# Four routed blocks of a run in three fp32r passes, on one Trainium2 core

## The chip, the cores and the metric

The kernel runs on one core of one Trainium2 chip. The metric is the device time in microseconds of one execution. The engines are called as in the profile: PE is TensorE, with PEld its weight loads, DVE is VectorE, ACT is ScalarE, POOL is GpSimd and SP is SyncE.

## What is computed

A macaron block over 8 sequences of 512 tokens with 128 channels: half a mixture-of-experts feed-forward (64 experts of width 32, the best 8 of each token, and two shared experts of width 256), then a state-space mixer, then the same feed-forward again with the same weights.

```python
def body(acc, p):
    W1, B1, W2, B2, e = p
    h = jax.nn.silu(xf @ W1 + B1) @ W2 + B2
    cw = jnp.sum(jnp.where(ti == e, tw, 0.0), axis=-1)
    return (acc + cw[:, None] * h, None)
...
x = x + 0.5 * _L0_ffn_ref(_layernorm(x, axis=-1), ...)
x = x + _L0_attn_ref(_layernorm(x, axis=-1), ...)
x = x + 0.5 * _L0_ffn_ref(_layernorm(x, axis=-1), ...)
```

All data are fp32. In the mixer each token's state is decayed by exp(dt * A), so sums of dt * A over the tokens of a tile are needed.

## The kernel before

**Runs and blocks.** A run is one feed-forward over one sequence of 512 tokens; there are 16 (`RUNS`). Hidden units are taken 128 at a time: 4 blocks hold the shared experts (k = 0 to 3), 16 hold four routed experts each (k = 4 to 19). So a run has 20 blocks and the program has 320 slots n, one block each. `order_of` deals the blocks over the places of a run: the shared ones at the places in `SHARED_AT[r % 3]`, the routed ones in order on the others. No expert is skipped; a token's weight for an expert that it didn't choose is zero.

**A block.** `up(n)` on PE is three fp32r products (L439 to L441), since weights and input are held as a rounded part and a rest (hi and lo). It fills one of three PSUM banks. ACT takes the silu (L629). For a routed block DVE multiplies with the gate rows, which a DMA has spread over the partitions, into `hidden` (L808). For a shared block from run 1 on ACT writes the silu twice, once rounded to fp32r (`h_hi`, L628), and DVE subtracts (`h_lo`, L815). `down(n)` adds into `acc_ps`: for a routed block one fp32 product (L466, which the profile shows as two records), for a split one three fp32r products (L457 to L459). A down comes `LAG` = 3 slots after its up, a split one `SPLIT_LAG` = 4. `up(n)` waits until the bank of block n-3 has been read, and the gating of n until row n-6 of `hidden` is free (`RING`).

**Order.** Every engine runs one program written out by slot. In slot n come the block, then steps of the mixer whose anchor is 31 + 30 b (`MT`, slots relative to it), then steps of the routers (`ROUTER`, relative to the run's start, by class: first, alone, or r % 3). An engine that waits holds all that is behind it in its own program. Steps that matter here: `stats` to `rstd` and `xn` normalise, `xnT` and `logits` are PE's, `peak` (DVE), `shifted` (POOL), `exp` (ACT), `top` and `rest` (DVE), `top_probs` and `cwq` (POOL), `cwT` transposes the weights on PE, ACT copies them (L664), and SP writes them to memory and reads them back spread out as gates (L371, L379).

**Sessions.** ACT must load another table of functions for exp. It does so twice for each of the 8 mixers: at slot 10 of the mixer for the softplus (L687, L693) and at slot 18 in `decays` (L696 to L706): load, exp of the sums of dt * A, exps of routers that are due, exps of four `seg` tiles as PE fills them, load the silu table again. In slots counted by 60, the second session is at slot 49 (place 9 of a class 2 run) and at slot 19 (place 19 of a class 0 run), four times each. After it come `tok` (ACT, L740), `cb_mask` and `mix` (DVE, L950, L953) and the product with `mix` on PE (L592). The sums themselves are three small fp32 products (L536), and the rows for `seg` are built by POOL (L1092, L1094) at `seg_rhs`.

**Start.** PE runs products on ones (L598) to keep busy before and between the first steps.

Of the kernel before, what the change touches and what calls it, by code (L numbers as in the profile page):

```python
# [47 lines left out]
RING = 6  # L48
# [133 lines left out]


SPLITS = [n for n in range(SLOTS) if is_split(n)]


def row_freed(s, n):

    if n < 0:
        return done(s["down_done"], -1)  # L190
    if is_split(n):
        return row_freed(s, n - RING)
    return done(s["down_done"], NTH_DOWN[n])
# [1028 lines left out]
```

## Time and profile before

| | |
|---|---|
| median of 3 runs | 714.82 us (714.24 to 715.13) |
| profiled execution | 716.01 us, its span 714.3 us |
| busy in the span | PE 695.5, PEld 491.7, DVE 481.9, ACT 500.5, POOL 266.9 us |
| instructions | 10278 |
| mean granted PE clock | 0.992 of the full level |

The profile is of one execution. Matmuls are pipelined and their ends are modelled, so the distance between the starts of two of them says more than their own duration. A time in brackets behind a row of a timeline is idle time of that engine before the instruction, with what ended it; idle time of an engine that is not the bottleneck costs nothing. L12 is line 12 of the kernel.

### The profile page before, as it was taken

The numbers are of one execution on the slowest core, as the hardware profiler recorded it, in microseconds if no ns is written. First come the engines' busy times: TensorE is split into PE (matmuls) and PEld (weight loads), VectorE is DVE, ScalarE is ACT, GpSimd is POOL, SyncE is SP. The second block draws the span as 40 slices with busy tenths as digits, with TensorE's granted clock in tenths as the row PEclk, the third lists the DMA queues.
The fourth block names the chain that finished last, engine by engine and source line by source line (L and its number), as shares of the span: only waits on it lengthen the run. The fifth ranks groups of instructions, "written<-read, shape, count | busy, mean of one in ns | idle before, by whom it ended". The sixth has DMA issues, their size and how long they took to land.

```text
span 714.3 us, 10278 instructions
## 1 busy us (share of the span) xinstructions
PE 695.5 (97%) x3084; PEld 491.7 (69%) x3084; DVE 481.9 (67%) x1255; ACT 500.5 (70%) x911; POOL 266.9 (37%) x459
## 2 busy tenths in 40 slices
PE   6999999999999999999999999999999999999997
PEld 5565766776677667766776777667767776776664
DVE  3365586679676866776768677776776787665543
ACT  4566886778756866787578668865886688455752
POOL 4221252527232544273416533543255254331200
PEclk9899999999999999999999999999999999999999
DMA  7444243223331323233323132332331424315352
GB/s 303 129 122 148 94 121 117 78 79 96 119 104 49 119 92 103 94 99 119 103 82 105 59 113 89 118 108 77 104 100 49 132 85 137 106 57 162 105 174 83
DMA packets 40646, 77.37 MB, mean 108 GB/s; under 512 B 4752, under 2 KB 4880, under 8 KB 40208
## 3 DMA queue, kind: packets, MB, share of 16 engines
q1 hardware_dynamic: 40304, 76.44, 33.4%
q8 instruction: 25, 0.41, 0.2%
q10 hardware_dynamic: 288, 0.29, 0.2%
q14 instruction: 29, 0.24, 0.1%
HBM read 72.51 MB, written 4.19 MB: 107 GB/s over the span
## 4 chain that ended last, share of the span: by engine, by line
PE 65%; ACT 16%; DVE 9%; issue 4%; POOL 4%; DMA 2%; DVEq 0%; SPq 0%; POOLq 0%; ACTq 0%
PE acc_ps L466 22%; PE up_ps L439 7%; PE up_ps L440 7%; PE up_ps L441 7%; ACT up_ps L629 4%; PE d_ps L592 3%; DVE hidden L808 3%; PE b_ps L419 2%; DVE gate_chan L916 2%; PE b_ps L488 1%; PE acc_ps L457 1%; PE acc_ps L458 1%; PE acc_ps L459 1%; ACT xn L634 1%; ACT gate_chan L729 1%
## 5 line engine op out<-in xcount | busy, mean ns | idle before, releaser
L629 ACT ACTIVATE up_ps<-up_ps,small 128x512 f32<-128x512 f32 x316 | 206.3, 658 | 129.1 <-PE up_ps L441 126.4
L466 PE MATMUL acc_ps<-hidden,w 128*128 128x512 f32 x520 | 266.6, 597 | 0.0
L808 DVE TENSOR_TENSOR hidden<-up_ps,gates 128x512 f32<-128x512 f32 x256 | 174.4, 687 | 133.8 <-ACT up_ps L629 104.8
L439 PE MATMUL up_ps<-xn_hi,w_hi 128*128 128x512 f32 x320 | 225.0, 703 | 3.4 <-ACT hidden L629 2.2
L440 PE MATMUL up_ps<-xn_lo,w_hi 128*128 128x512 f32 x320 | 126.6, 396 | 0.0
L441 PE MATMUL up_ps<-xn_hi,w_lo 128*128 128x512 f32 x320 | 126.3, 395 | 0.0
L439 PEld LDWEIGHTS up_ps<-xn_hi,w_hi 128*128 128x128 f32 x320 | 60.8, 190 | 65.4 <-issue 47.0
L466 PEld LDWEIGHTS acc_ps<-hidden,w 128*128 128x128 f32 x520 | 91.3, 191 | 18.4 <-issue 4.6
L440 PEld LDWEIGHTS up_ps<-xn_lo,w_hi 128*128 128x128 f32 x320 | 61.0, 190 | 59.3 <-issue 57.0
L441 PEld LDWEIGHTS up_ps<-xn_hi,w_lo 128*128 128x128 f32 x320 | 60.3, 188 | 14.5
L815 DVE TENSOR_TENSOR h_lo<-up_ps,h_hi 128x512 fp32r<-128x512 f32 x60 | 41.3, 689 | 34.4 <-ACT up_ps L629 29.7
L628 ACT ACTIVATE h_hi<-up_ps,small 128x512 fp32r<-128x512 f32 x60 | 41.3, 688 | 30.3 <-PE up_ps L441 29.3
L1121 POOL TENSOR_SCALAR mean_sq<-sum_sq 128x1 f32<-128x1 f32 x32 | 6.7, 211 | 118.8 <-ACT square L747 118.5
L1106 POOL TENSOR_TENSOR dx_after<-tok,dt_after 128x256 f32<-128x256 f32 x24 | 16.0, 666 | 64.5 <-ACT tok L740 64.5
L1058 POOL TENSOR_TENSOR xn_lo<-r_xT,xn_hi 128x512 fp32r<-128x512 f32 x16 | 20.4, 1276 | 42.2 <-ACT xn_hi L653 42.2
L592 PEld LDWEIGHTS d_ps<-dx,mix 128*128 128x128 f32 x256 | 33.3, 192 | 4.2 <-issue 2.7
L916 DVE SCALAR_TENSOR_TENSOR gate_chan<-d_ps,small,gate_chan 128x511 f32<-128x511 f32 (+2 forms) x48 | 35.6, 742 | 0.6
L592 PE MATMUL d_ps<-dx,mix 128*128 128x64 f32 x256 | 32.3, 269 | 1.2 <-DVE mix L953 1.2
L1092 POOL TENSOR_TENSOR seg_hi<-dA_hi,upto 128x512 fp32r<-128x512 f32 x32 | 33.3, 1042 | 0.0
L1094 POOL TENSOR_TENSOR seg_lo<-dA_lo,upto 128x512 fp32r<-128x512 f32 x32 | 33.3, 1042 | 0.0
L634 ACT ACTIVATE r_xn<-x_res,r_shift,r_rstd 128x128 f32<-128x128 f32 x64 | 26.4, 494 | 7.5 <-POOL r_shift L1049 7.4
L1042 POOL TENSOR_SCALAR r_var<-r_moments 128x4 f32<-128x4 f32 x16 | 3.1, 193 | 71.3 <-DVE r_moments L834 71.2
(199 smaller groups left out, 1249.1 us busy)
## 6 DMA issues: line engine op xcount, KB each, us to landing
gates<-gate_rows SPq DMA_DIRECT2D x256, 256.0 KB, 3.5
gate_rows<-weights SPq DMA_DIRECT2D x16, 128.0 KB, 2.3
out_x<-x_res SPq DMA_DIRECT2D x8, 256.0 KB, 3.6
x_res<-in_x SPq DMA_DIRECT2D x1, 1536.0 KB, 14.2
w<-in_w SPq DMA_DIRECT2D x1, 1280.0 KB, 10.6
gate_chan<-in_w SPq DMA_DIRECT2D x1, 1024.0 KB, 7.9
x_res<-in_x SPq DMA_DIRECT2D x2, 256.0 KB, 7.2
seg<-in_win SPq DMA_DIRECT2D x1, 386.0 KB, 11.0
```

Source lines behind the costliest of these rows:

```text
L439: nc.tensor.matmul(o, wh, m.xn_hi[:, r % 2, :], start=True, stop=False)
L440: nc.tensor.matmul(o, wh, m.xn_lo[:, r % 2, :], start=False, stop=False)
L441: nc.tensor.matmul(o, wl, m.xn_hi[:, r % 2, :], start=False, stop=True).then_inc(s["up_ready"], 1)
L466: nc.tensor.matmul(m.acc_ps[:, :], m.w2[:, w], m.hidden[:, n % RING, :], start=first, stop=last).then_inc(s["down_done"], 1)
L592: last = nc.tensor.matmul(d_ps[:, h * HD:(h + 1) * HD], m.mix[:, t % 2, h, :], m.dx[:, t % 2, h * HD:(h + 1) * HD], start=True, stop=True)
L628: nc.scalar.activation(m.h_hi[:, nth_split(n) % PART_RING, :], o, ACT.Silu, bias=bias)
L629: nc.scalar.activation(o if is_routed(n) or is_split(n) else m.hidden[:, n % RING, :], o, ACT.Silu, bias=bias).then_inc(s["silu_done"], 1)
L634: last = nc.scalar.activation(o[:, t, :], m.x[:, b, t * D:(t + 1) * D], ACT.Identity, bias=shift[:, t:t + 1], scale=rstd[:, t:t + 1])
L808: nc.vector.tensor_tensor(m.hidden[:, n % RING, :], m.up_ps[n % UP_BANKS][:, :], m.gates[:, g % GATE_RING, :], ALU.mult).then_inc(s["gated ...
L815: nc.vector.tensor_tensor(m.h_lo[:, i % PART_RING, :], m.up_ps[n % UP_BANKS][:, :], m.h_hi[:, i % PART_RING, :].bitcast(F32), ALU.subtract ...
L916: nc.vector.scalar_tensor_tensor(m.chan[:, c, back:], m.bank[bank][:, 0:SEQ - back], m.conv_w[:, c, TAPS - 1 - back:TAPS - back], m.chan[: ...
L1092: nc.gpsimd.tensor_tensor(m.seg_hi[:, i, :, :], m.dA_hi[:, t, :].bitcast(F32).unsqueeze(2).to_broadcast([P, NH, P]), upto, ALU.mult)
```

## The change

Routed blocks k = 6, 10, 17 and 18 (`SPLIT_ROUTED`) of runs 1 to 15 go down in three fp32r products, as the shared ones do. Their gated rows in `hidden` are rounded by ACT into `h_hi` and subtracted by POOL into `h_lo`, both one slot after the gating; POOL does so first in its slot, ACT after the slot's silu. PE's down of such a block waits for POOL. Their row of `hidden` is free when POOL has read it. Every split block now goes down 3 slots after its up. The weights for these four blocks are split at the start (ACT and DVE, one more instruction each per block).

Beside that: the mixer's sums are three fp32r products over both parts of dt * A, with the masks in fp32r, and DVE adds the two parts and frees the bank before ACT takes the exp; `RING` goes from 6 to 5; `cwq` has one buffer in place of two and waits for the transpose of the run before; 9 and 5 products on ones are put behind up(2) and up(3); and steps of the schedule move, the places of the shared blocks among them.

The copied blocks stand at places 3, 9, 17 and 18 of a class 0 run, 2, 8, 17 and 18 of a class 1 run, and 4, 8, 16 and 18 of a class 2 run.

```diff
+WARM_UPS = {2: 9, 3: 5}
-RING = 6
+RING = 5
...
-RT = dict(rows_out=0, ffn_y=23, ffn_yT=24, store=33)
+RT = dict(rows_out=0, ffn_y=23, ffn_yT=24, store=28)
 ROUTER = {
-    "first": dict(stats=-18, moments=-17, rstd=-17, xn=-17, xnT=-11, xn_hi=-11, logits=-11, peak=-7, shifted=-8,
-             exp=-4, top=-7, rest=-5, top_probs=-3, cwq=-3, cwT=3, rows_out=0),
-    "alone": dict(stats=-19, moments=-19, rstd=-16, xn=-16, xnT=-14, xn_hi=-10, logits=-12, peak=-11, shifted=-15,
-             exp=-9, top=-10, rest=-6, top_probs=-8, cwq=-8, cwT=-2),
-    0: dict(stats=-19, moments=-19, rstd=-17, xn=-16, xnT=-14, xn_hi=-7, logits=-13, peak=-12, shifted=-13, exp=-11,
-       top=-11, rest=-11, top_probs=-11, cwq=-4, cwT=-1),
-    1: dict(stats=-21, moments=-18, rstd=-18, xn=-15, xnT=-11, xn_hi=-11, logits=-10, peak=-10, shifted=-9, exp=-9,
-       top=-8, rest=-8, top_probs=-5, cwq=-4, cwT=-4),
-    2: dict(stats=-29, moments=-29, rstd=-27, xn=-27, xnT=-25, xn_hi=-16, logits=-23, peak=-23, shifted=-22,
-       exp=-21, top=-23, rest=-10, top_probs=-5, cwq=-5, cwT=-2),
+    "first": dict(stats=-19, moments=-17, rstd=-18, xn=-18, xnT=-11, xn_hi=-11, logits=-9, peak=-8, shifted=-8,
+             exp=-4, top=-8, rest=-3, top_probs=-1, cwq=1, cwT=3, rows_out=-3),
+    "alone": dict(stats=-19, moments=-18, rstd=-19, xn=-16, xnT=-14, xn_hi=-7, logits=-12, peak=-12, shifted=-13,
+             exp=-10, top=-9, rest=-8, top_probs=-11, cwq=-7, cwT=-3),
+    0: dict(stats=-19, moments=-18, rstd=-17, xn=-16, xnT=-14, xn_hi=-5, logits=-13, peak=-12, shifted=-12, exp=-11,
+       top=-11, rest=-11, top_probs=-12, cwq=-5, cwT=-1),
+    1: dict(stats=-17, moments=-15, rstd=-16, xn=-13, xnT=-11, xn_hi=-11, logits=-10, peak=-10, shifted=-8, exp=-9,
+       top=-9, rest=-7, top_probs=-5, cwq=-4, cwT=-4),
+    2: dict(stats=-29, moments=-29, rstd=-27, xn=-26, xnT=-25, xn_hi=-15, logits=-23, peak=-23, shifted=-23,
+       exp=-21, top=-20, rest=-9, top_probs=-8, cwq=-6, cwT=-3),
 }
...
-Z_AT, Z_BANK = [2, 4, 8, 7], "daac"
+Z_AT, Z_BANK = [2, 4, 8, 6], "daac"
...
-     taps=[1, 2, 2], conv_silu=4, seg_rhs=[14, 16, 16, 16], seg=[15, 18, 18, 19], decays=18, pre=20, mix=21,
-     main=23, y=23, state_dec=21, yT=27, rms=27, out=28)
...
-SHARED_AT = [[0, 4, 7, 9], [3, 7, 15, 16], [0, 4, 16, 17]]
+     taps=[1, 2, 2], conv_silu=4, seg_rhs=[13, 16, 16, 16], seg=[15, 18, 18, 19], decays=18, pre=20, mix=21,
+     main=23, y=23, state_dec=18, yT=27, rms=27, out=28)
...
+SHARED_AT = [[0, 5, 7, 12], [3, 7, 12, 16], [0, 3, 14, 17]]
...
-SPLIT_LAG = 4
-HI_AT = -2
-LO_AT = 0
+SPLIT_LAG = 3
+HI_AT = 1
+LO_AT = 1
+SPLIT_ROUTED = [6, 10, 17, 18]
...
-    return n >= BLOCKS and not is_routed(n)
...
+    return n >= BLOCKS and (not is_routed(n) or block_of(n) in SPLIT_ROUTED)
+
+
+def is_copied(n):
+
+    return is_split(n) and is_routed(n)
...
+            if is_copied(n):
+                pe.wait_ge(*done(s["h_lo_copied"], NTH_COPIED[n]))
+            else:
+                pe.wait_ge(*done(s["h_lo"], nth_shared(n) - SHARED))
...
-            pe.wait_ge(*done(s["dA"], b))
-            dA16 = m.dA[:, :, :].rearrange("p t h -> p (t h)")
-            for i, w in enumerate((m.upto, m.after, m.ones)):
-                last = nc.tensor.matmul(b_ps[:, i * TPB * NH:(i + 1) * TPB * NH], w[:, :], dA16,
+            pe.wait_ge(*done(s["dA_lo"], b))
+            if b == 0:
+                pe.wait_ge(*done(s["masks_r"], 0))
+            parts = m.dA_parts[:, :, :, :].rearrange("p u t h -> p (u t h)")
+            for i, w in enumerate((m.upto_r, m.after_r, m.ones_r)):
+                last = nc.tensor.matmul(b_ps[:, i * 2 * TPB * NH:(i + 1) * 2 * TPB * NH], w[:, :], parts,
                                         start=True, stop=True)
...
+    def h_hi(n):
+        act.wait_ge(*parts_freed(s, NTH_SPLIT[n]))
+        act.wait_ge(*done(s["gated"], nth_routed(n)))
+        nc.scalar.activation(m.h_hi[:, NTH_SPLIT[n] % PART_RING, :], m.hidden[:, n % RING, :], ACT.Copy
+                             ).then_inc(s["h_hi"], 1)
...
+        if rel == MT["sums"]:
+            dve.wait_ge(*done(s["b_ready"], nth_use("b", "sums", b)))
+            nc.vector.tensor_reduce(m.sums[:, :].rearrange("p (i c) -> p i c", i=3),
+                                    b_ps[:, 0:6 * TPB * NH].rearrange("p (i u c) -> p i c u", i=3, u=2), AX.X, ALU.add
+                                    ).then_inc(s["b_read"], 1)
...
+            if r:
+                pool.wait_ge(*done(s["b_ready"], nth_use("b", "cwT", r - 1)))
...
+    def h_lo(n):
+        i = NTH_SPLIT[n] % PART_RING
+        pool.wait_ge(*done(s["h_hi"], NTH_COPIED[n]))
+        nc.gpsimd.tensor_tensor(m.h_lo[:, i, :], m.hidden[:, n % RING, :], m.h_hi[:, i, :].bitcast(F32), ALU.subtract
+                                ).then_inc(s["h_lo_copied"], 1)
```

## Rows read from the trace of the kernel before

**Rows 1.** The page: span, busy shares, granted clock in 40 slices.

```profile
span 714.3 us, 10278 instructions
...
PE 695.5 (97%) x3084; PEld 491.7 (69%) x3084; DVE 481.9 (67%) x1255; ACT 500.5 (70%) x911; POOL 266.9 (37%) x459
...
PEclk9899999999999999999999999999999999999999
```

**Rows 2.** Timeline of PE: start us, us, engine, line, op, operands, count.

```profile
431.70 0.40 PE L457 MATMUL acc_ps<-h_hi,w_hi 128*128 128x512 f32 x1
...
432.17 0.39 PE L459 MATMUL acc_ps<-h_lo,w_hi 128*128 128x512 f32 x1
432.40 1.02 PE L466 MATMUL acc_ps<-hidden,w 128*128 128x512 f32 x2
432.86 0.80 PE L439 MATMUL up_ps<-xn_hi,w_hi 128*128 128x512 f32 x1
433.50 0.39 PE L440 MATMUL up_ps<-xn_lo,w_hi 128*128 128x512 f32 x1
...
433.95 0.29 PE L508 MATMUL a_ps<-wz_hi,xT_hi 128*128 128x260 f32 x1
```

**Rows 3.** Groups by line and shape: busy us, mean ns, idle before.

```profile
L457 PE MATMUL acc_ps<-h_hi,w_hi 128*128 128x512 f32 x60 | 24.5, 408 | 0.0
...
L1058 POOL TENSOR_TENSOR xn_lo<-r_xT,xn_hi 128x512 fp32r<-128x512 f32 x16 | 20.4, 1276 | 42.2 <-ACT xn_hi L653 42.2
...
L653 ACT ACTIVATE xn_hi<-r_xT 128x512 fp32r<-128x512 f32 x16 | 10.1, 629 | 0.6
...
L845 DVE TENSOR_REDUCE peak<-logits 128x4 f32<-128x256 f32 x16 | 6.6, 415 | 0.3
```

**Rows 4.** Timeline of PE around the sums of one mixer.

```profile
456.81 0.29 PE L536 MATMUL b_ps<-dA,upto 128*128 128x16 f32 x2
...
457.71 0.39 PE L549 MATMUL d_ps<-seg_lo,after_r 128*128 128x512 f32 x1
```

**Rows 5.** Timeline of ACT around a session at slot 19.

```profile
457.01 0.66 ACT L629 ACTIVATE up_ps<-up_ps,small 128x512 f32<-128x512 f32 x1 [0.35 <-PE up_ps L441]
457.69 1.28 ACT L696 ACT_TABLE_LOAD   x1
...
462.76 1.24 ACT L629 ACTIVATE up_ps<-up_ps,small 128x512 f32<-128x512 f32 x2
```

**Rows 6.** Timeline of PE and its weight loads in that stretch.

```profile
460.04 0.19 PEld L547 LDWEIGHTS c_ps<-seg_hi,after_r 128*128 128x128 f32 x1 [0.35 <-ACT seg L704]
...
467.43 1.08 PE L592 MATMUL d_ps<-dx,mix 128*128 128x64 f32 x8 [0.31 <-DVE mix L953]
```

**Rows 7.** Timelines of ACT and PE around a session at slot 49.

```profile
250.13 0.59 ACT L704 ACTIVATE seg<-c_ps 128x512 f32<-128x512 f32 x1
...
251.07 0.39 PE L547 MATMUL c_ps<-seg_hi,after_r 128*128 128x512 f32 x1
```

**Rows 8.** Timeline of runs 0 and 1: where they wait.

```profile
20.55 1.09 PE L419 MATMUL b_ps<-ident,cwq 128*128 128x128 f32 x4 [1.24 <-POOL cwq L1073]
...
56.53 0.69 DVE L808 TENSOR_TENSOR hidden<-up_ps,gates 128x512 f32<-128x512 f32 x1 [3.77 <-DMA gates<-gate_rows]
...
57.27 0.50 PE L439 MATMUL up_ps<-xn_hi,w_hi 128*128 128x512 f32 x1 [0.50 <-DVE hidden L808]
```

**Rows 9.** Timeline of the end: last up, last downs, last silu.

```profile
705.74 0.40 PE L441 MATMUL up_ps<-xn_hi,w_lo 128*128 128x512 f32 x1
705.98 3.60 PE L466 MATMUL acc_ps<-hidden,w 128*128 128x512 f32 x8
706.18 0.66 ACT L629 ACTIVATE up_ps<-up_ps,small 128x512 f32<-128x512 f32 x1 [0.89 <-PE up_ps L441]
```

**Rows 10.** Timeline of DVE: one operation beside POOL's work, and alone.

```profile
465.86 0.70 DVE L950 TENSOR_TENSOR cb_mask<-tok,upto 128x128 f32<-128x128 f32 x1
...
474.91 0.29 DVE L950 TENSOR_TENSOR cb_mask<-tok,upto 128x128 f32<-128x128 f32 x1
```

More of the change, by code:

```diff
@@ L184 @@
 SPLITS = [n for n in range(SLOTS) if is_split(n)]
+NTH_SPLIT = {n: i for i, n in enumerate(SPLITS)}
+COPIED = [n for n in SPLITS if is_copied(n)]
+NTH_COPIED = {n: i for i, n in enumerate(COPIED)}
+SPLIT_BLOCKS = [*range(SHARED), *SPLIT_ROUTED]
 def row_freed(s, n):
@@ L363 @@
     "neg_abs", "exp_na", "ln_u", "u", "u_inv", "u_fix", "ln1p", "dt", "dA", "dt_after",
-    "dA_hi", "dA_lo", "after_r", "seg_rhs", "z_silu", "dx", "dx_after", "skip", "cb_mask", "mix", "state", "y_sum", "yg", "state_dec",
+    "dA_hi", "dA_lo", "masks_r", "sums", "seg_rhs", "z_silu", "dx", "dx_after", "skip", "cb_mask", "mix", "state", "y_sum", "yg", "state_dec",
     "sum_sq", "mean_sq", "inv_rms", "mixed"]
@@ L433, in up @@
             elif is_split(back):
-                pe.wait_ge(*done(s["h_lo"], nth_split(back)))
+                pe.wait_ge(*done(s["h_lo"], nth_shared(back) - SHARED))
             else:
@@ L493, in router @@
             pe.wait_ge(*done(s["cwq"], r))
-            transposed(b_ps, [m.cwq[:, r % 2, t, :, :].rearrange("p u e -> p (u e)") for t in range(TPB)],
+            transposed(b_ps, [m.cwq[:, t, :, :].rearrange("p u e -> p (u e)") for t in range(TPB)],
                        s["b_ready"])
@@ L626, in block @@
         bias = m.small[:, C_B1 + block_of(n):C_B1 + block_of(n) + 1]
-        if is_split(n):
-            nc.scalar.activation(m.h_hi[:, nth_split(n) % PART_RING, :], o, ACT.Silu, bias=bias)
+        if is_split(n) and not is_routed(n):
+            nc.scalar.activation(m.h_hi[:, NTH_SPLIT[n] % PART_RING, :], o, ACT.Silu, bias=bias)
         nc.scalar.activation(o if is_routed(n) or is_split(n) else m.hidden[:, n % RING, :], o, ACT.Silu, bias=bias
@@ L696, in decays @@
         nc.scalar.preload_act_table(ACT.Exp)
-        act.wait_ge(*done(s["b_ready"], nth_use("b", "sums", b)))
-        nc.scalar.activation(m.decay[:, :, :, :].rearrange("p i t h -> p (i t h)"),
-                             b_ps[:, 0:3 * TPB * NH], ACT.Exp).then_inc(s["b_read"], 1)
+        act.wait_ge(*done(s["b_read"], nth_use("b", "sums", b)))
+        nc.scalar.activation(m.decay[:, :, :, :].rearrange("p i t h -> p (i t h)"), m.sums[:, :], ACT.Exp
+                             ).then_inc(s["sums"], 1)
         session_exps(anchor(b) + MT["decays"])
@@ L754, in w1_hi @@
         nc.scalar.activation(m.w1_hi[:, w], m.w1_raw[:, w], ACT.Copy).then_inc(s["w1_hi"], 1)
+    def h_hi(n):
+        act.wait_ge(*parts_freed(s, NTH_SPLIT[n]))
+        act.wait_ge(*done(s["gated"], nth_routed(n)))
+        nc.scalar.activation(m.h_hi[:, NTH_SPLIT[n] % PART_RING, :], m.hidden[:, n % RING, :], ACT.Copy
+                             ).then_inc(s["h_hi"], 1)
     def w2_hi():
         act.wait_ge(s["w2_in"], 16)
-        nc.scalar.activation(m.w2_hi[:, :], m.w2[:, 0:SHARED * P], ACT.Copy).then_inc(s["w2_hi"], 1)
+        nc.scalar.activation(m.w2_hi[:, 0:SHARED * P], m.w2[:, 0:SHARED * P], ACT.Copy).then_inc(s["w2_hi"], 1)
+        for i, k in enumerate(SPLIT_ROUTED):
+            last = nc.scalar.activation(m.w2_hi[:, (SHARED + i) * P:(SHARED + i + 1) * P], m.w2[:, k * P:(k + 1) * P],
+                                        ACT.Copy)
+        last.then_inc(s["w2_hi"], 1)
     def b2_hi():
@@ L765, in win_hi @@
         act.wait_ge(s["consts"], 4)
-        nc.scalar.activation(m.after_r[:, :], m.after[:, :], ACT.Copy).then_inc(s["after_r"], 1)
+        for o, mask in ((m.upto_r, m.upto), (m.ones_r, m.ones), (m.after_r, m.after)):
+            last = nc.scalar.activation(o[:, :], mask[:, :], ACT.Copy)
+        last.then_inc(s["masks_r"], 1)
         act.wait_ge(s["win_in"], 16)
@@ L1014, in vector_program @@
             gated(n)
-        if 0 <= n < SLOTS and is_split(n):
+        if 0 <= n < SLOTS and is_split(n) and not is_copied(n):
             h_lo(n)
@@ L1020, in vector_program @@
         if n == WT["w2_lo"]:
[L1021 to L1023 removed]
+            dve.wait_ge(*done(s["w2_hi"], 1))
+            nc.vector.tensor_tensor(m.w2_lo[:, 0:SHARED * P], m.w2[:, 0:SHARED * P],
+                                    m.w2_hi[:, 0:SHARED * P].bitcast(F32), ALU.subtract)
+            for i, k in enumerate(SPLIT_ROUTED):
+                o = slice((SHARED + i) * P, (SHARED + i + 1) * P)
+                last = nc.vector.tensor_tensor(m.w2_lo[:, o], m.w2[:, k * P:(k + 1) * P], m.w2_hi[:, o].bitcast(F32),
+                                               ALU.subtract)
+            last.then_inc(s["w2_lo"], 1)
         if n == WT["b2_lo"]:
@@ L1142, in pool_program @@
     for n in range(-LEAD, SLOTS + TAIL):
+        if n - LO_AT in NTH_COPIED:
+            h_lo(n - LO_AT)
         for b, rel in mixers_at(n):
```

40 lines of the change are left out of this document (21 added, 19 removed).

## The prediction

> **What bounds the kernel now.** I read the page first: span, busy shares, granted clock [rows 1]. The reader is to see that TensorE (PE) is busy 97% of the span and that its clock is at the full level in all but the second of 40 slices (0.8). A busy share could hide pipelining, so I looked next at when PE's instructions start, in a crowded stretch [rows 2]. Starts follow each other with no hole: the first of three passes of a shared block's down at 431.70, the last at 432.17, the next instruction at 432.40, so 0.70 us for the block. The fp32 down of a routed block starts at 432.40; the up that follows it starts its second pass at 433.50 and the next work at 433.95. The pair takes 1.55 us. An up alone is three passes of the same kind, 0.70 us, so the fp32 down costs 0.85 to 0.86 us. PE is the bound nearly everywhere, and its rate is what the change buys. I then looked for the places where PE does wait, since an engine with more work can only cost there: the two ScalarE (ACT) sessions [rows 5 to 7], the gates of runs 0 and 1 [rows 8], the end [rows 9]. A slot (one block) is 714.3 / 320 = 2.2 us on average and 1.56 us where there is only an up and a down.
>
> **The change, part by part.** The sum is made against the profiled execution's own 716.0 us (span 714.3, and 1.7 outside it). The median of the runs is 714.8, 1.2 lower, and the change in us is carried over to it.
>
> *Downs.* Runs 1 to 15 have four copied blocks each, 60 in all. Each goes from 0.86 to 0.70 us [rows 2]: 60 x 0.16 = **-9.5 us**, if PE stays the bound. Bounds: 0 where another engine sets the pace, -9.5 where PE does.
>
> *Mixer sums.* Three fp32 products of 16 columns become three fp32r ones of 32 columns. Before, from the start of the first (456.81) to the second pass of what follows (457.71) is 0.90 us; one ordinary pass of that is 0.23, so the sums cost 0.67 [rows 4]. The trace has no fp32r pass of 32 columns. Upper bound: three of the 512-column passes, 0.70, no gain. Lower: nothing, a gain of 0.67. The columns are one sixteenth of 512 and a weight load remains, so I take 0.27, 8 x 0.4 = **-3.2 us** (0 to -5.4). VectorE (DVE) adds eight reductions; ACT loads its table for 1.28 us at that moment [rows 5], which hides a reduction of 96 numbers. Without that cover each would cost up to the 0.42 us of the nearest reduction, which reads 256 numbers [rows 3].
>
> *What feeds the copied downs.* ACT gets 60 copies of 0.63 us (nearest row: the same shape for xn_hi) and GpSimd (POOL) 60 subtractions of 1.28 us (nearest row: xn_lo) [rows 3]: 38 and 77 us of work. Both have room on average (500 and 267 of 714 us busy), so their cost is nothing where slack covers it. It is the whole duration where it stands in a chain on which PE waits. The copy waits for the gating by DVE, and behind it in ACT's queue stand the mixer and router steps of that slot, the session among them.
>
> *The session at slot 19 of a class 0 run.* Blocks 17 and 18 are copied, so two copies stand ahead of the table load. ACT waited 0.35 us in this stretch [rows 5], which takes part of one; the session starts about 0.8 us late. Its length is fixed: 457.69 to the next activation at 462.76. PE already waits for it twice, for a seg tile (0.35) and for the mix (0.31) [rows 6]. So in this stretch PE follows ACT. What PE saves there (sums 0.4, two downs 0.3) is lost and the lateness comes on top: 0.7 + 0.8 = 1.5 us, in four runs: **+6.0 us** (0 to +8). In favour of less: the step `top` of the following router, which held the gating of block 18 behind the session's exp, leaves this slot.
>
> *The session at slot 9 of a class 2 run.* One copy ahead of it (block at place 8), 0.63 us. PE's fourth seg product comes at 251.07; its bank is freed by the first seg exp, 250.13 with 0.59 us, 250.7 [rows 7]. With 0.6 later for ACT and 0.4 earlier for PE that is a wait of about 0.6: 4 x 0.6 = **+2.4 us** (0 to +4.5, the upper end where POOL's segment products, pushed back by a subtraction, hold the router's exp too).
>
> *Elsewhere in steady state.* From the start of the last pass of up(n+1) to silu 0.44 us, silu 0.66 [rows 9], copy 0.63, subtraction 1.28 [rows 3], with two hand-overs of about 0.07: 3.15 us. In plain slots PE comes to down(n) after the rest of that pass (0.23), a down, a whole slot and an up: 0.23 + 0.86 + 1.56 + 0.70 = 3.35 us. Slack is 0.20, less 0.16 for each neighbour that is split as well. I take **+0.8 us** in all (0 to +9, below).
>
> *RING 6 to 5, one copy of cwq.* The row of n-5 goes down at slot n-2 at the latest; the gating of n needs it two slots later. `cwq` waits for the transpose of the run before, 20 slots back. Nothing, unless POOL is more than a slot late.
>
> *Start.* `cwT` of runs 1 and 2 moves a slot (1.56 us) forward. DVE waited 3.77 us for run 1's gates and PE followed it (57.27, with 0.50 of idle time in its row, and again one slot on) [rows 8]: **-1.5 us** (0 to -1.7). The 14 warm-up products fill PE's holes before 20.55 [rows 8]. The half-level stretch there could vanish, but PE then runs into run 0's gates, which its faster pace hardly moves. The weights' preparation adds four copies of 0.3 us on ACT and as many subtractions on DVE before a session in slot 10. I take 0 for both together (-2 to +3).
>
> *End.* Blocks 17 and 18 of the last run are copied. Last silu at 706.18, copy of 318 about 706.8, subtraction 707.5 to 708.8, its down to 709.5, the last down to 710.4. Before, the last four downs run from 705.98 without a hole, 4 x 0.85 to 709.4 [rows 9]: **+1.0 us** (+0.3 to +1.3).
>
> *A rule against the row.* DVE's cb_mask took 0.70 us beside POOL and 0.29 us alone [rows 10]; the gating (one input from PSUM) shows no such split. The Trainium skill, "SBUF — State Buffer", "Who interferes with whom", says that VectorE with two SBUF inputs and a GpSimd instruction that reads SBUF exclude each other for a whole instruction. By that rule the trace agrees, and each h_lo could hold a mixer product by up to 1.28 us. In the sum I put nothing for it.
>
> **Sum:** -9.5 - 3.2 + 6.0 + 2.4 + 0.8 - 1.5 + 1.0 = **-4.0 us**, so 712.0 for a profiled execution and **710.8 us** as the median.
>
> **Rivals.** *All of it arrives.* The moved steps (`top`, `shifted`, segment products a slot earlier) keep both sessions on time; only PE counts: -9.5 - 3.2 - 1.5 + 1.0 = -13.2, **701.6 us**. For it: ACT is free 30% of the time. Against it: the sessions' length and their two waits are in the trace.
>
> *The copied chain is late everywhere (slower).* Place: PE before the first pass of a copied down. The slack of 0.20 us is my arithmetic from different stretches. If POOL's queue or the copy's place behind silu(n+1) makes the chain late by x at each of 60 blocks, the time is 710.8 + 60x. It decides at x = 0.07 us (no gain) and at 0.12 us gives **718.0**. For it: POOL stands in 6 us of segment products just then. Against it: in the mixer stretches a slot is well over 1.56 us.
>
> *Port contention.* If the subtraction meets cb_mask or mix in the eight session stretches, each meeting adds 0.4 to 1.3 us: 8 x 0.6 = 5, **715.6**, no change. It is the page's rule as a mechanism of this kernel.
>
> *The clock falls again at the start.* If PE, faster up to slot 7, waits for run 0's gates and gets a half-level stretch later, that costs up to the 3.4 us that half of a 6.8 us stretch is: **714.2**, no change.
>
> *The passes are no faster.* 0.70 against 0.86 stands in the trace; I give this 2%.
>
> **How the numbers follow.** Forecast 0.43, all arrives 0.25, late chain 0.12, contention 0.06, clock 0.07, passes 0.02; 0.05 is left for none of these. A measurement of this kernel can tell about 0.2% from no change: 713.4 and 716.2 are the bounds. Faster: 0.43 + 0.25 and a part of contention, clock and the rest, 0.74. Slower: the late chain and a little of the rest, 0.14. Same: 0.12. The range reaches down to 703.0, nearly to the full gain, and up to 716.5, to the first part of the late chain.
>
> **What would show it.** Right: L466 has 400 rows, the three split passes 120 each, 0.70 us from start to start; the session's table load in class 0 runs comes 0.8 us later after its silu(18); PE's wait for mix grows from 0.31 to about 1 us; eight sums of about 0.3 us; the last down of 318 starts after a hole of over 1 us. Wrong: PE waits on h_lo in most of the 60 blocks (the slower rival), or no wait in the session stretches at all (the full gain), or a second half-level stretch after 27 us.

## The result: 2.1% slower, and the profile after

| | before | after |
|---|---|---|
| median | 714.75 us (4 runs) | 730.16 us (729.46 to 730.24) |
| ratio to before, 95% interval | | 1.0212 [1.0199, 1.0224] |
| span of the profiled execution | 714.3 us | 728.4 us |

The forecast was 710.8 us in a range of 703.0 to 716.5. It missed by 19 us and had the wrong sign. The page of the changed kernel, for [rows 1] to [rows 3]; in a group the numbers behind the bar are busy us, mean ns, idle time before it:

```profile
span 728.4 us, 10604 instructions
PE 690.5 (95%) x3148; PEld 500.7 (69%) x3148; DVE 488.1 (67%) x1267; ACT 530.0 (73%) x977; POOL 345.7 (47%) x519
PEclk8999999999999999999999999999999999999999
L481 PE MATMUL acc_ps<-hidden,w 128*128 128x512 f32 x400 | 204.0, 594 | 0.0
L1175 POOL TENSOR_TENSOR h_lo<-hidden,h_hi 128x512 fp32r<-128x512 f32 x60 | 78.7, 1315 | 72.3 <-ACT h_hi L778 71.3
L472 PE MATMUL acc_ps<-h_hi,w_hi 128*128 128x512 f32 x120 | 53.3, 444 | 1.9 <-POOL h_lo L1175 1.9
L778 ACT ACTIVATE h_hi<-hidden 128x512 fp32r<-128x512 f32 x60 | 37.5, 624 | 0.5 <-PE acc_ps L474 0.4
```

The change did what it says: 120 split downs, 400 rows of fp32 downs, 60 copies of 0.62 us, 60 subtractions of 1.3 us. PE is busy 5 us less in a span 14 us longer. ACT has 30 us more and POOL 79 us more. The clock is at the full level from the second slice on. So the time is in PE's waits. The view of waits of the changed kernel (engine, line waited for, us in total, times, longest):

```profile
PE b_ps L430 <- ACT r_xn L653: 10.9, 5, 4.2
PEld c_ps L564 <- ACT seg L723: 10.3, 8, 1.3
PE c_ps L564 <- ACT seg L723: 6.8, 8, 0.9
PEld acc_ps L472 <- POOL h_lo L1175: 4.8, 9, 1.1
PE d_ps L609 <- DVE mix L991: 2.5, 4, 0.6
POOL state_dec L1160 <- DVE state L998: 19.8, 8, 4.5
```

The same view of before:

```profile
PE b_ps L419 <- ACT r_xn L634: 3.3, 1, 3.3
PEld c_ps L547 <- ACT seg L704: 1.4, 4, 0.4
PE d_ps L592 <- DVE mix L953: 1.2, 4, 0.3
```

One wait for r_xn is at the start in both kernels; the other four are new, and the waits for seg and mix have grown. Of the 60 copied blocks only nine show a wait for h_lo, on the weight loads (PEld); on the products themselves (PE) it is six, 1.9 us in all. The session at slot 19, in the timelines of ACT and PE (start us, us, engine, line; in brackets the idle time before), for [rows 4] to [rows 6]:

```profile
323.28 0.65 ACT L648 ACTIVATE up_ps<-up_ps,small 128x512 f32<-128x512 f32 x1
323.85 0.63 ACT L778 ACTIVATE h_hi<-hidden 128x512 fp32r<-128x512 f32 x1
324.50 1.28 ACT L715 ACT_TABLE_LOAD   x1
...
329.60 1.24 ACT L648 ACTIVATE up_ps<-up_ps,small 128x512 f32<-128x512 f32 x2
```

```profile
323.01 0.18 PE L553 MATMUL b_ps<-dA_parts,upto_r 128*128 128x32 f32 x1
...
323.58 0.39 PE L566 MATMUL d_ps<-seg_lo,after_r 128*128 128x512 f32 x1
...
325.60 0.40 PE L452 MATMUL up_ps<-xn_hi,w_lo 128*128 128x512 f32 x1
326.88 0.50 PE L564 MATMUL c_ps<-seg_hi,after_r 128*128 128x512 f32 x1 [0.88 <-ACT seg L723]
...
327.45 0.39 PE L472 MATMUL acc_ps<-h_hi,w_hi 128*128 128x512 f32 x1
...
328.15 0.39 PE L450 MATMUL up_ps<-xn_hi,w_hi 128*128 128x512 f32 x1
...
334.28 0.74 PE L609 MATMUL d_ps<-dx,mix 128*128 128x64 f32 x5 [0.62 <-DVE mix L991]
```

The copy stands between silu and table load: from the start of the one to the start of the other are 1.22 us, 0.68 before. The session itself is as long as it was, 5.10 us from its first load to the next silu, 5.07 before. The split down takes 0.70 us (327.45 to 328.15). From the last pass of the up to the segment product are 1.28 us (325.60 to 326.88) where an undisturbed pass is 0.23. The wait for mix is 0.62, from 0.31. A new hole, in the timeline of PE and then of ACT, at the transposes of r_xn for a class 2 run:

```profile
312.04 0.39 PE L452 MATMUL up_ps<-xn_hi,w_lo 128*128 128x512 f32 x1
314.09 0.63 PE L430 MATMUL b_ps<-ident,r_xn 128*128 128x128 f32 x4 [1.66 <-ACT r_xn L653]
```

```profile
311.62 0.81 ACT L748 ACTIVATE gate_chan<-a_ps,small 128x512 f32<-128x512 f32 x1
312.29 1.66 ACT L653 ACTIVATE r_xn<-x_res,r_shift,r_rstd 128x128 f32<-128x128 f32 x4
```

The prediction didn't look here: `xn` of a class 2 run moved from 27 to 26 slots ahead of it, into a slot in which the mixer's eviction (L748) stands ahead of it on ACT, while PE's `xnT` stayed at 25.

The end, for [rows 9], in PE's timeline; and the start, for [rows 8]: one wait of PE for the gating is left, in run 0, and the one at 57.27 for run 1 is gone.

```profile
28.90 0.50 PE L450 MATMUL up_ps<-xn_hi,w_hi 128*128 128x512 f32 x1 [1.25 <-DVE hidden L841]
...
720.34 0.50 PE L472 MATMUL acc_ps<-h_hi,w_hi 128*128 128x512 f32 x1 [0.23 <-POOL h_lo L1175]
...
721.91 0.50 PE L472 MATMUL acc_ps<-h_hi,w_hi 128*128 128x512 f32 x1 [0.60 <-POOL h_lo L1175]
```

### The profile page after: what moved, and what is told of

Its sections match the earlier page's. It is cut to its first block and busy times, and to the rows that moved or that the text cites. A ratio compares the mean times of both kernels' runs of the same rounds, so it can differ in the third digit from the quotient of the medians.

```text
span 728.4 us, 10604 instructions
## 1 busy us (share of the span) xinstructions
PE 690.5 (95%) x3148; PEld 500.7 (69%) x3148; DVE 488.1 (67%) x1267; ACT 530.0 (73%) x977; POOL 345.7 (47%) x519
## 5 line engine op out<-in xcount | busy, mean ns | idle before, releaser
L481 PE MATMUL acc_ps<-hidden,w 128*128 128x512 f32 x400 | 204.0, 594 | 0.0
L450 PE MATMUL up_ps<-xn_hi,w_hi 128*128 128x512 f32 x320 | 198.8, 621 | 1.7 <-DVE hidden L841 1.2
L1175 POOL TENSOR_TENSOR h_lo<-hidden,h_hi 128x512 fp32r<-128x512 f32 x60 | 78.7, 1315 | 72.3 <-ACT h_hi L778 71.3
L481 PEld LDWEIGHTS acc_ps<-hidden,w 128*128 128x128 f32 x400 | 70.4, 189 | 14.2 <-issue 1.9
L452 PEld LDWEIGHTS up_ps<-xn_hi,w_lo 128*128 128x128 f32 x320 | 60.1, 188 | 14.3
L472 PE MATMUL acc_ps<-h_hi,w_hi 128*128 128x512 f32 x120 | 53.3, 444 | 1.9 <-POOL h_lo L1175 1.9
L473 PE MATMUL acc_ps<-h_hi,w_lo 128*128 128x512 f32 x120 | 47.5, 396 | 0.0
L474 PE MATMUL acc_ps<-h_lo,w_hi 128*128 128x512 f32 x120 | 47.5, 396 | 0.0
L778 ACT ACTIVATE h_hi<-hidden 128x512 fp32r<-128x512 f32 x60 | 37.5, 624 | 0.5 <-PE acc_ps L474 0.4
## 6 DMA issues: line engine op xcount, KB each, us to landing
seg<-in_win SPq DMA_DIRECT2D x1, 386.0 KB, 10.9
```

The costliest lines, as they stand in the source:

```text
L450: nc.tensor.matmul(o, wh, m.xn_hi[:, r % 2, :], start=True, stop=False)
L452: nc.tensor.matmul(o, wl, m.xn_hi[:, r % 2, :], start=False, stop=True).then_inc(s["up_ready"], 1)
L472: nc.tensor.matmul(m.acc_ps[:, :], m.w2_hi[:, w], m.h_hi[:, i, :], start=first, stop=False)
L473: nc.tensor.matmul(m.acc_ps[:, :], m.w2_lo[:, w], m.h_hi[:, i, :], start=False, stop=False)
L474: nc.tensor.matmul(m.acc_ps[:, :], m.w2_hi[:, w], m.h_lo[:, i, :], start=False, stop=last).then_inc(s["down_done"], 1)
L481: nc.tensor.matmul(m.acc_ps[:, :], m.w2[:, w], m.hidden[:, n % RING, :], start=first, stop=last).then_inc(s["down_done"], 1)
```

## The experiments

All ratios are to before, with their 95% intervals. "After" is the changed kernel, "the schedule" its numbers in ROUTER, RT, Z_AT, MT, SHARED_AT, SPLIT_LAG and WARM_UPS.

### Which half of the change costs: copies or schedule

```diff
-SPLIT_ROUTED = [6, 10, 17, 18]
+SPLIT_ROUTED = []
```

> The changed kernel with no routed block split: the 60 downs are single fp32 products again, and the 60 copies on ScalarE and 60 subtractions on GpSimd are gone. All moved steps, the fp32r sums and the start stay. Theory A (the copies cost the time, on the engines that feed TensorE): the loss of 15.4 us goes, 712 us or below. Theory B (the moved router and mixer steps cost it, above all the normalised input of class 2 runs, on which TensorE waits 1.82 us four times): the copies saved what their passes save, so the time stays near 728 or rises to 735.

Measured 723.29 us, 1.0112 [1.0097, 1.0127], between the two theories: about half of the loss goes with the copies. Then only ROUTER as before:

> The changed kernel with the ROUTER table of the kernel before, but top of class 2 at -20 (with the added reduction it can't stay ahead of the session). Theory A: 727 to 731, nothing changes. Theory B: the 1.82 us before the transposes of class 2 runs goes (4 times), the time is 720 to 723.

Measured 737.19 us, 1.0309 [1.0294, 1.0325]. Both theories missed: with copies the router's old rows cost another 7 us. Then the whole schedule as before (class 2's `top` at -20, no warm-ups), with the four copies, and without them:

> The copies on the schedule of the kernel before: ROUTER (top of class 2 at -20), MT, Z_AT, SHARED_AT, SPLIT_LAG and store as before, no added warm-up products; sums in fp32r, RING 5 and one cwq buffer as in the change. Theory A: 725 to 732. Theory B: 708 to 714, the gain that the passes promise less what two sessions cost.

> As the run with the old schedule and the copies, but without the copies: only the fp32r sums, RING 5, one cwq buffer and the move of top are left of the change. Both theories: 711 to 714, the sums' gain of some 3 us. If it is above 716, the small edits (RING 5, cwq, the reduction ahead of the session) are a third cause.

Measured 758.42 us, 1.0603 [1.0587, 1.0620] with copies, 715.01 us, 1.0001 [0.9991, 1.0010] without. The kernel with copies fits neither theory, and the one without missed the expected gain of 3 us. So the fp32r sums, `RING` 5, one `cwq` and the move of `top` make no difference together, within 0.7 us by the interval. The copies cost 43 us in the old schedule and 7 in the new one, and the new schedule by itself costs 8.3 (723.3 against 715.0). The moved steps pay for themselves only with copies. The sums are faster on PE in both kernels that have them, yet nothing arrives. PE of the kernel without copies in the old schedule:

```profile
316.63 0.18 PE L553 MATMUL b_ps<-dA_parts,upto_r 128*128 128x32 f32 x1
...
317.20 0.39 PE L566 MATMUL d_ps<-seg_lo,after_r 128*128 128x512 f32 x1
...
319.22 0.40 PE L452 MATMUL up_ps<-xn_hi,w_lo 128*128 128x512 f32 x1
320.01 0.50 PE L564 MATMUL c_ps<-seg_hi,after_r 128*128 128x512 f32 x1 [0.39 <-ACT seg L723]
```

From 316.63 to 317.20 are 0.57 us where before has 0.90 [rows 4]; 3.4 us on, PE waits until ACT has read the bank, at the time that the session sets. Slot by slot, each slot 19 session gains 0.32 us at the sums and loses 0.47 one slot on; each slot 49 session gains 0.3 and loses 0.16 (0.4 in one).

### Which of the copies

```diff
-SPLIT_ROUTED = [6, 10, 17, 18]
+SPLIT_ROUTED = [17, 18]
```

> The changed kernel with only blocks 17 and 18 copied (30 copies, two of them ahead of the session at slot 19). Without copies it was 723.3, with all four 730.2. Theory S (copies cost where they stand ahead of a session): 17 and 18 cost most, two each in 4 sessions, 1.5 us each time against 30 x 0.16 saved: 723.3 + 6 - 4.8 + waits = 725 to 728. Theory Q (every copied block costs alike, 0.27 us beyond its saving): 726.7.

Measured 729.38 us, 1.0202 [1.0187, 1.0217]; with `[6, 10]` instead:

> The changed kernel with only blocks 6 and 10 copied (30 copies, one of them ahead of each session at slot 49 and of the softplus session at slot 11). Theory S: 4 x 0.6 less 4.8 saved, 720 to 723. Theory Q: 726.7.

Measured 727.33 us, 1.0173 [1.0156, 1.0190]. Over the kernel without copies 17 and 18 cost 6.1 and 6 and 10 cost 4.0; all four cost 6.9, less than the sum of 10.1. No pair is free. Copies of 17 and 18 cost more than either theory allowed; copies of 6 and 10 came near Theory Q, which says that each copied block costs alike, and not to Theory S.

### What of a copy costs: passes, ACT or POOL

Copies and subtractions are made and waited for, but the down of a copied block is one fp32 product that doesn't use them (its row of `hidden` is then free after the down, not after the subtraction):

> The changed kernel in which the copies and subtractions are all made and TensorE still waits for them, but the 60 downs are one fp32 product each, from the unsplit row (same result, the split rows go unused). It prices the passes alone. If TensorE sets the pace outside the sessions: 60 x 0.16 = 9.5 us more than the changed kernel, less what falls into waits, 735 to 740. If the feeding engines set the pace everywhere: 730 to 732.

Measured 732.89 us, 1.0251 [1.0236, 1.0266], between the two forecasts and near that of the feeding engines. Next the same with POOL subtracting 32 of 512 columns, then with ACT copying 32 as well:

```diff
-        nc.gpsimd.tensor_tensor(m.h_lo[:, i, :], m.hidden[:, n % RING, :], ...
+        nc.gpsimd.tensor_tensor(m.h_lo[:, i, 0:32], m.hidden[:, n % RING, 0:32], ...
```

> The run with all copies made and fp32 downs (732.9 us; the split rows go unused there, so the result is the same), with the 60 subtractions on GpSimd 32 columns wide in place of 512: some 1 us less each. Theory P (what costs is GpSimd's work and its place in GpSimd's queue): 724 to 727. Theory Q (what costs is the copy in ScalarE's queue): 731 to 733.

> As the run with narrow subtractions, and the 60 copies on ScalarE are 32 columns wide too, some 0.4 us less each. Theory P: within 1 us of the run before it. Theory Q: 724 to 727, near the 723.3 us without any copy.

Measured 728.88 us, 1.0190 [1.0173, 1.0207] and 724.56 us, 1.0130 [1.0115, 1.0145]. Each theory got half: POOL's work and ACT's cost about the same. The ladder, in medians; its step of 1.3 is within the intervals of its two kernels, the others are not:

| step | us | difference |
|---|---|---|
| before, or old schedule without copies | 715.0 | |
| new schedule, no copies | 723.3 | +8.3 |
| + 32-column copies and subtractions | 724.6 | +1.3 |
| + whole copies on ACT | 728.9 | +4.3 |
| + whole subtractions on POOL | 732.9 | +4.0 |
| + three fp32r passes (after) | 730.2 | -2.7 |

Why do the passes give 2.7 where the prediction's term is 9.5? PE's span splits in work and waits: for each PE instruction I took the time to the start of the next, and for each three neighbouring lines the undisturbed value (the lowest tenth over all these kernels together); what is above it counts as waiting. The levels depend by some us on how that value is taken; the differences between rows hold to about 1 us.

| kernel | PE work, us | PE waiting, us |
|---|---|---|
| before | 672.7 | 36.7 |
| old schedule, no copies | 670.0 | 38.3 |
| new schedule, no copies | 673.1 | 43.4 |
| + narrow copies and subtractions | 673.1 | 44.8 |
| + whole copies | 673.1 | 49.5 |
| + whole subtractions | 673.1 | 53.4 |
| after | 664.2 | 59.3 |

The passes save 8.9 us of work, near the 9.5 of the prediction, and 5.9 us of that turn into waiting. It is spread over many places: in the waits view PE's wait for mix is 1.2 us in all with fp32 downs and 2.5 in after, and that for r_xn 9.9 and 10.9. The sums save 2.7 and give 1.6 back in this count. The 14 added warm-up products account for the 3.1 us of work between the second and third row.

The copies' 4.3 us stand at the sessions: from the last pass of the up to the fourth segment product PE takes 0.79 us with narrow copies and 1.27 with whole ones, in the class 0 sessions, 0.80 and 1.20 in the class 2 ones: 4 x 0.48 + 4 x 0.40 = 3.5. Without copies it is 0.66 and 0.63, so the 1.3 of the narrow ones stands there too. Of the subtractions' 4.0 about 3.5 are waits for h_lo. Two rows of the waits view, of the kernel with whole subtractions (the one with narrow ones has 1.0 us in 2 waits):

```profile
PEld acc_ps L463 <- POOL h_lo L1177: 5.0, 9, 1.3
PE acc_ps L463 <- POOL h_lo L1177: 1.7, 6, 0.4
```

The two rows are idle time of two engines and overlap, so their sum is not PE's loss. Slot by slot against the kernel with narrow subtractions, PE loses 0.5 us at one place in each 60 slots (four times, behind the slot 49 session), 0.2 at two single blocks and 1.0 at the end. Another 0.3, twice, stands before the product with `wout`.

### What the old schedule lacks

In the old schedule, with copies of 6 and 10 alone:

> The old schedule (715.0 us without copies, 758.4 with all four) with only blocks 6 and 10 copied. Theory R (on the old places three or four split blocks follow each other, at places 15 to 18, and the three rows of h_hi and h_lo hold ScalarE until a down has passed): without 17 and 18 most of the 43 us goes, 717 to 722. Theory Q (the old schedule has no room for any copy): half of it, 736.

Measured 746.83 us, 1.0444 [1.0428, 1.0460]. Neither theory holds: two of the four copies make 31.8 of the 43.4 us. POOL's timeline:

```profile
60.79 1.29 POOL L1175 TENSOR_TENSOR h_lo<-hidden,h_hi 128x512 fp32r<-128x512 f32 x1 [12.94 <-ACT h_hi L778]
62.16 0.20 POOL L1085 TENSOR_SCALAR r_var<-r_moments 128x4 f32<-128x4 f32 x1
```

POOL stood 12.9 us before a subtraction whose copy wasn't there, with the router's `r_var` behind it. Most of that cost nothing, since DVE had the input of `r_var` ready only at 59.42; from there to 62.16 it was held, 2.7 us. r_xn came late and PE waited 3.04 us until 65.84. Behind this wait the granted clock was 0.50 from 66.8 to 70.2 us, and each fp32r pass took 0.43 us in place of 0.23: another 1.4 us. The same happened in slots 286 and 287 (3.2 us, then half level from 681.2 to 684.6). If that is the mechanism, `rstd` two slots earlier takes it away:

```diff
-    "alone": dict(stats=-19, moments=-19, rstd=-16, ...
+    "alone": dict(stats=-19, moments=-19, rstd=-18, ...
```

> The run with copies of 6 and 10 on the old schedule (746.8 us) with one number moved: rstd of the runs of class alone at -18 in place of -16, so that GpSimd takes the statistics of run 2 (and of the last run) ahead of the subtraction of slot 22 (282) and not behind it. Theory H (head of the queue: GpSimd sat 12.9 us on the copy that it subtracts from, its statistics and through them ScalarE's normalising and TensorE's transposes waited behind): the two jumps of some 4.5 us at slots 28 and 290 go, 738 us. Theory W (it is the work of GpSimd and ScalarE): within 1 us of 746.8.

Measured 740.96 us, 1.0358 [1.0343, 1.0374], and POOL:

```profile
58.87 0.19 POOL L1085 TENSOR_SCALAR r_var<-r_moments 128x4 f32<-128x4 f32 x1 [11.65 <-DVE r_moments L867]
...
60.67 1.30 POOL L1175 TENSOR_TENSOR h_lo<-hidden,h_hi 128x512 fp32r<-128x512 f32 x1
```

5.9 us for one number of one class, nearer to Theory H than to W. In the two traces 4.2 us go at slots 26 and 27 and 4.7 at 286 and 287, the waits and the half-level stretches behind them; 1.2 and 1.2 come back where this run has half-level stretches of its own (from 250.2 and from 540.3 us, 3.4 us each). So the order in POOL's queue makes 5.9 of the 31.8 us that these copies cost in the old schedule; where the rest stands was not tried.

### What of the new schedule costs 8.3 us

Each of these kernels is after, or after without copies (723.3), with one group of numbers put back as before. After, with class 2's `xn` at -27:

> The changed kernel with one number back: xn of class 2 runs at -27 in place of -26. Theory B1 (ScalarE normalises class 2's input just behind silu and a tap of slot 14, and TensorE's transposes one slot later wait 1.82 us for it, 4 times): the wait shrinks by the silu and tap that now stand behind it, 1.3 us each, time 724 to 726. If the chain through VectorE's statistics and GpSimd's rstd is what comes late, nothing changes, 730.

Measured 730.25 us, 1.0216 [1.0201, 1.0231], no change, although the hole is mostly gone. PE's timeline:

```profile
313.12 0.63 PE L430 MATMUL b_ps<-ident,r_xn 128*128 128x128 f32 x4 [0.48 <-ACT r_xn L653]
...
317.18 0.63 PE L430 MATMUL b_ps<-ident,cwq 128*128 128x128 f32 x4 [1.57 <-POOL cwq L1118]
```

The wait for r_xn fell from 1.66 to 0.48 us and the next one, 4 us on, for the weights `cwq` of the run before, is 1.57 us; by the waits view it is 6.3 us in four, 1.5 in after. POOL begins `cwq` when DVE's `rest` allows, and that came no earlier. The hole had covered this wait: slot by slot PE gains 1.18 us in slots 75, 135, 195 and 255 and loses 1.18 in the slot behind each. The `cwq` here is that of a class 1 run, whose `rest` the change moved from -8 to -7 while `cwT` stayed at -4: again a producer moved and its consumer not.

Without copies, the places of the shared blocks:

> The moved schedule without copies (723.3 us) with the shared blocks back at their places of before (SHARED_AT). Theory B2 (the shared block at place 12 of class 0 runs puts a second silu of 0.57 us into ScalarE's catching up after the softplus session, so r_xn comes 1.67 us late for TensorE's transposes, 4 times): 715 to 718. If the moved router and mixer steps are the cause: 722 to 724.

Measured 722.19 us, 1.0097 [1.0082, 1.0112], as forecast for the moved steps and not as Theory B2 has it. Without copies, the router's rows of classes 0 to 2 (`top` of class 2 at -20):

> The moved schedule without copies (723.3 us) with the router rows of classes 0, 1 and 2 as before (top of class 2 at -20). If the moved router steps cost the 8 us: 714 to 717. If the mixer's moves, the split lag of 3 and the shared places cost it: 721 to 724.

Measured 722.50 us, 1.0106 [1.0089, 1.0123], again not the 714 to 717 of a single cause. Without copies, one projection's place, and two of the mixer's numbers:

```diff
-Z_AT, Z_BANK = [2, 4, 8, 6], "daac"
+Z_AT, Z_BANK = [2, 4, 8, 7], "daac"
```

> After without copies (723.3), with one number more of before: the fourth gate projection of a class 0 mixer at place 7 again, not 6 (Z_AT). Theory (ACT is bunched behind the session of slot 10): in the kernel without copies PE waits 1.51 us for the r_xn transposes at 311.40, because ACT's queue has that projection's eviction (0.81 us at 308.93) and a shared block's rounding (0.67 us) ahead of r_xn (309.60). With the eviction behind r_xn again, that wait falls to about 0.7 us or to nothing: 4 x 0.8 to 4 x 1.5, so 717.3 to 720.1 us, ratio 1.003 to 1.008. Rival (POOL's wait for the state is the cause): nothing changes here, 723.3 us, ratio 1.011.

```diff
-     taps=[1, 2, 2], conv_silu=4, seg_rhs=[13, 16, 16, 16], ...
+     taps=[1, 2, 2], conv_silu=4, seg_rhs=[14, 16, 16, 16], ...
-     main=23, y=23, state_dec=18, yT=27, rms=27, out=28)
+     main=23, y=23, state_dec=21, yT=27, rms=27, out=28)
```

> After without copies (723.3), with the mixer's numbers of before for the decayed state (state_dec at 21, not 18) and for the first segment product (14, not 13). Rival (POOL waits for the state that DVE has yet to make, 27.5 us in eight waits and 11.5 in eight, and what is queued behind it, the router's r_var and the segment products, comes late): these waits vanish and with them the late r_xn, 4 x 1.5 to 4 x 2, so 715.3 to 717.3 us, ratio about 1.002. Theory (POOL's waits there cover idle time; r_var after them still waits 5.02 us for DVE): 722.5 to 723.5 us, ratio 1.010 to 1.012.

Measured 722.82 us, 1.0115 [1.0098, 1.0132] and 725.52 us, 1.0148 [1.0133, 1.0163]. The first is no change beyond the interval, as its rival had it; in the second neither forecast was met. The projection that was moved isn't the one whose eviction stands ahead of r_xn: L748 belongs to the convolution's channels, whose places the change leaves alone, and r_xn got behind it by the move of `xn`. And POOL's long wait for the state is not what costs: it is gone, and the kernel is 2.2 us slower (two numbers were put back together, so which of them costs that isn't known).

Put side by side, the traces name two holes that come with the new schedule and go with the router's rows of before. In the new schedule without copies, POOL's timeline and PE's:

```profile
240.74 1.04 POOL L1134 TENSOR_TENSOR seg_lo<-dA_parts,upto 128x512 fp32r<-128x512 f32 x1
```

```profile
240.89 0.39 PE L452 MATMUL up_ps<-xn_hi,w_lo 128*128 128x512 f32 x1
241.93 0.47 PE L564 MATMUL c_ps<-seg_hi,after_r 128*128 128x512 f32 x1 [0.66 <-POOL seg_lo L1134]
```

That is 0.8 us lost (1.04 less 0.23), four times; the r_xn hole there is 1.90 less 0.23, four times. A hole of 0.7 that the old schedule has in each 60 slots, before the transposes of the mixer's xn, is gone: 4 x (0.8 + 1.67 - 0.7) = 7.1 us. The fourth segment product adds 0.36 us in the class 2 sessions (0.65 from the last pass of the up, 0.29 in the old schedule) and takes off 0.12 in the class 0 ones: 4 x 0.24, 1.0 us. Together these come to 8.1 of the 8.3. With the router's rows of before, ACT and PE:

```profile
308.47 1.65 ACT L653 ACTIVATE r_xn<-x_res,r_shift,r_rstd 128x128 f32<-128x128 f32 x4
...
310.58 0.79 ACT L748 ACTIVATE gate_chan<-a_ps,small 128x512 f32<-128x512 f32 x1
```

```profile
310.27 0.63 PE L430 MATMUL b_ps<-ident,r_xn 128*128 128x128 f32 x4 [0.27 <-ACT r_xn L653]
...
312.61 0.50 PE L564 MATMUL c_ps<-seg_hi,after_r 128*128 128x512 f32 x1 [0.33 <-DVE gate_chan L945]
```

The eviction is behind r_xn again, the wait is 0.27, and the next one, for gate_chan, is 0.33; the total falls by 0.8 us, not by 7. The hole at seg_lo is gone too, but in the same 60 slots two others come: 0.7 us before a product with mix, and 0.4 or 0.8 before the transposes of another run's r_xn. So the holes are where the 8.3 us stand, and closing one opens the next, as with copies above: several chains (r_xn, `cwq`, gate_chan, mix, the segment products) are late together.

### The new start alone

Before with the 14 warm-ups, and with them and the new rows "first" and "alone":

> The kernel before with the 14 warm-up products alone. By my own sum: TensorE is done sooner with the first downs and then waits for run 0's gates, 714.5 to 715. If the half-level stretch after 19.8 us goes and counts in full: 712.

> The kernel before with two edits of the change alone: the 9 and 5 warm-up products, and the ROUTER rows first and alone. No copies, sums as before. The changed kernel was 2.1 us ahead at slot 24 to 50. If that comes from these edits: 712.5 to 713.5, faster than both kernels. If the run-1 gain is lost again at the next session: 715.

Measured 715.17 us, 1.0003 [0.9994, 1.0013] and 713.60 us, 0.9983 [0.9974, 0.9993]. The warm-ups gain nothing; with the two rows it is 1.3 us less than before. This is the one version that beats both kernels, by 0.17%.

## Why the prediction was wrong, by its own steps

The forecast was -4.0 us, the ladder comes to +15.2. Of the 19.2 between them 9.8 are the moved steps (+8.3, the start's gain within it, where the sum has 0 for them and -1.5 for the start), 6.8 the downs and 3.2 the mixer sums; what feeds the downs was put 0.6 too high.

**What bounds the kernel.** "PE is the bound nearly everywhere, and its rate is what the change buys" was the step that failed first. It isn't true of what the change makes: PE's work fell by 8.5 us (672.7 to 664.2) and its waiting rose by 22.6. In before PE's inputs come in time; how little they have to spare, the busy shares didn't show.

**Downs, -9.5.** The price of a pass was right (8.9 us of work saved; 60 x 0.16 is 9.6, where the sum has 9.5); the term was not. 2.7 us arrived. The bound "0 where another engine sets the pace" was in the text; the value taken was the other end. Slot by slot the gain over the kernel with fp32 downs is about 0.4 us from slot 120 to 240 with its 24 copied blocks, and 1.2 us from slot 281 to 315 with seven: it stays where no mixer's steps run (the last of them is in slot 281).

**Mixer sums, -3.2.** The pass was right here too (0.57 against 0.90 us, so 0.33 and not 0.40 each), and nothing arrived that the interval of 0.7 us can tell, by the kernel that has them and no copies. The step that failed is that this and the sessions were taken from separate stretches: the sums stand 3 us ahead of a wait that ACT's clock sets. At the slot 19 session the prediction said so ("what PE saves there is lost"); at the slot 49 session it put the gain on the same wait. There about half of it stayed, and the slot 19 sessions lost that again, 0.47 us each for 0.32.

**Feeding, +0.8 outside of the sessions.** ACT's copies cost 4.3 and POOL's subtractions 4.0, and 1.3 went for what narrow ones need. The session terms (+6.0 and +2.4, with +0.8 and +1.0) come to 10.2 for all of the feeding, of which 2.8 (4 x 0.7) is the loss of PE's savings at slot 19; what was measured is 9.6 for the feeding and 6.8 lost of the passes. For the copies mechanism and place were right and the size was near. Of the subtractions it had the end right; the 0.5 us at each block behind a slot 49 session it had only as "elsewhere". The table load came 0.54 us later behind its silu where 0.8 was forecast, and the wait for mix grew to 0.62 us, not to 1. That wait grew with the passes alone: with copies made and fp32 downs it is 0.3 still. It is where the slot 19 session takes the passes' gain, as the prediction had it.

**The moved steps, taken as nothing.** This is the mis-sized term that turned the sign: +8.3 us. The prediction priced `top` and the start and left `xn`, `moments`, `seg_rhs`, the shared places and the lag of the splits without a price; the segment products stood only in the rival in which all of it arrives, as a help. Each number would have had its row: r_xn of a class 2 run had an eviction of 0.8 us put ahead of it while PE's transposes stayed where they were. To see it, ACT's queue had to be laid out in the new order for that class. The wait for `cwq` behind it would have needed the same of DVE and POOL.

**Start, -1.5.** The two rows bring about 1.3 and the warm-ups nothing, as put. DVE's wait for run 1's gates fell from 3.77 to 1.1 us, and PE no longer waits behind it.

**End, +1.0.** From the last pass of the last up to the end of the span are 8.6 us before (705.74 to 714.3) and 9.5 after (718.86 to 728.4). Right, and both downs wait for h_lo, though for 0.6 us at most and not for over 1.

**`RING` 5.** `down_slot` puts the down of the block at place 0 one slot later than the prediction had it, at n-1, so the margin was one slot and not two. The kernel without copies on the old schedule has it and is as fast as before, so it did no harm.

**The rivals.** "The copied chain is late everywhere" had the sign but not the place: h_lo was waited for nine times, not at 60 blocks. Contention came, but not where the rival put it, and PE didn't pay for it. No product for mix was slowed (692 ns in the mean of 32, 738 before); cb_mask met a subtraction four times and took 352 ns in the mean of these, 282 alone. The meeting that shows is another, in the slot before the softplus session of a class 0 run: DVE's `neg_abs`, whose two inputs are both in SBUF, beside POOL's subtraction (timeline of POOL and DVE in after), and the same instruction where the subtraction is narrow:

```profile
159.08 1.29 POOL L1175 TENSOR_TENSOR h_lo<-hidden,h_hi 128x512 fp32r<-128x512 f32 x1
159.44 0.97 DVE L973 SCALAR_TENSOR_TENSOR neg_abs<-dt_raw 128x16 f32<-128x16 f32 x1
```

```profile
159.94 0.17 DVE L975 SCALAR_TENSOR_TENSOR neg_abs<-dt_raw 128x16 f32<-128x16 f32 x1
```

Its 0.97 us end with POOL's subtraction, at 160.4; it is so four times in all. And four subtractions beside another such DVE instruction (L894, 0.78 us) took 1.73 us in place of 1.29. So the rule of the Trainium skill ("SBUF — State Buffer", "Who interferes with whom"), which fits the two rows in [rows 10], fits these too. Slot by slot the kernel with whole subtractions loses nothing at these places to the one with narrow ones. No second stretch at the half level came: it lies from 7.5 to 14.3 us alone. "All of it arrives" was refuted by every kernel with copies.

**What stays open.** Which of the moved steps make the 8.3 us. Four groups of numbers put back one at a time gave 1.1, 0.8, 0.5 and -2.2 us, the smaller ones near the noise, so it is two or more together. Whether the lag of the splits (4 to 3) or `store` (33 to 28) is among them wasn't tried.

## What to carry to other kernels

A busy share of 97% says that PE's inputs come in time as things are, not that a faster PE brings its gain: ask of each saved piece which wait comes next behind it, and count the gain only up to that wait. When a diff moves numbers in a schedule, lay out the queue of each engine in the new order for one run of each class and price every step whose producer moved and whose consumer did not. Work given to an idle engine costs by what stands behind it in that engine's queue: 60 copies of 0.62 us cost 4.3 us, with ACT idle for more than a quarter of the time.

## What of the hardware was not expected

The first fp32r pass behind small fp32 products looks slow, and isn't. From a split down's first pass to its second are 0.32 us in the median of the 41 that stand behind transposes in after, and 0.23 behind an fp32r pass, so such a down seems to take 0.78 us and to gain half as much over the 0.86 of fp32. But it also starts earlier: 0.03 us behind the start of the last transpose, where an fp32 down starts 0.11 behind it. So from the start of that transpose until the down has taken its share of PE are 0.11 + 0.86 = 0.97 us with fp32 and 0.03 + 0.78 = 0.81 with three passes (each read to the second pass of the up behind the down, less one pass), and the gain is the full 0.16. When starts are compared, the first one has to be that of the instruction ahead.
